# A four-layer graph network: a new order between layers 1 and 2, and the set-up of layers 3 and 4 moved into the layers before them

### What is the reference?

```python
# layer 1: pre-norm attention, 8 heads, and an MLP
x1 = x + softmax(q @ k.T / sqrt(32) + where(adj > 0, 0.1 * adj * adj, -inf)) @ v @ wo + bo   # q, k, v from ln(x)
x = x1 + gelu(ln(x1) @ w1 + b1) @ w2 + b2
# layer 2: masked attention, 8 heads, post-norm
x = ln(x + softmax(where(adj == 0, -inf, q @ k.T / sqrt(32))) @ v @ Wo + bo)
# layer 3: masked attention, one head of 256, post-norm
x = ln(x + softmax(where(adj == 0, -inf, (x @ Wq) @ (x @ Wk).T / 16)) @ (x @ Wv) @ Wo + bo)
# layer 4: mean of the neighbours per edge label 1..4, then a GRU cell and a norm
out = relu(concat(mean_d(x)) @ Wd.T + bd)
r = sigmoid(out @ Wri.T + bri + x @ Wrh.T + brh)
z = sigmoid(out @ Wzi.T + bzi + x @ Wzh.T + bzh)
n = tanh(out @ Wni.T + bni + r * (x @ Wnh.T + bnh))
x = ln((1 - z) * n + z * x)
```

### Which lines change?

1. `ORDERS_0_TO_1` is another list of the same work. Its core, ACT's part around the gelus of graph 15:

```diff
-        copy.16@16 exp.18@16 exp.19@16 gelu.0@15 exp.20@16 gelu.1@15 copy.18@16 exp.21@16 exp.22@16 gelu.2@15
-        raw.0@16 exp.23@16 gelu.3@15 copy.20@16 copy.21@16 exp.24@16 exp.25@16 gelu.4@15 exp.26@16 gelu.5@15
-        copy.23@16 exp.27@16 gelu.6@15 exp.28@16 fhia.0@17 gelu.7@15 fhia.1@17 copy.25@16 qhi.0@17 qhi.1@17
...
+        fhib.1@15 exp.18@16 copy.16@16 exp.19@16 copy.18@16 exp.20@16 exp.21@16 exp.22@16 gelu.0@15 freshhi.3@16
+        gelu.1@15 raw.0@16 gelu.2@15 gelu.3@15 gelu.4@15 gelu.5@15 copy.20@16 gelu.6@15 gelu.7@15 fhia.0@17
+        copy.21@16 exp.23@16 fhia.1@17 exp.24@16 exp.25@16 exp.26@16 copy.23@16 qhi.0@17 qhi.1@17 exp.27@16
```

2. `load_weights` is gone. Buffers of layers 1 and 2 that are free by then (`w1`, `w2`, `norm`, `adj`, `gelu`) become `Shared`; layer 4's weights and first inputs are `Late`. The weights of layer 3 are fetched and split inside layer 2, those of layer 4 inside layer 3, and the first two graphs' inputs of each are fetched before the seam:

```diff
-                for g in range(2 * graphs - STREAMS, 2 * graphs):
-                    stored.wait(sp, g, 16)
+                    if (k, g) == ("loadbias", graphs + 4):
+
+                        sp.wait_ge(fresh_lo, 4)
+                        for n in range(4):
+                            sp.dma_start(shared.fresh[n], w_third[n].rearrange("(t p) m -> p t m", p=P))\
+                                .then_inc(shared.fresh_loaded[n], 16)
+                    if (k, g) == ("loadbias", graphs + 14):
+                        sp.wait_ge(shared.fresh_lo, 4)
+                        for n in range(STREAMS):
+                            stored.wait(sp, graphs + n, 16)
+                            sp.dma_start(shared.x[n], rows(out[n])).then_inc(shared.x_loaded.of(n), 16)
+                            sp.dma_start(shared.edges[n], rows(no_edge[n])).then_inc(shared.bias_loaded.of(n), 16)
...
+                    if k == "raw" and i and graphs + 6 <= g < graphs + 10:
+                        n = g - graphs - 6
+                        act.wait_ge(shared.fresh_loaded[n], 16)
+                        act.activation(shared.halves[n][0], shared.fresh[n], ACT.Copy).then_inc(shared.fresh_hi, 1)
...
+                    if k == "loadx" and 3 <= g < 10:
+                        n = g - 3
+                        sp.dma_start(late.fresh[n], w_late[late.names[n]].rearrange("(t p) m -> p t m", p=P))\
+                            .then_inc(late.loaded[n], 16)
...
+                    if (k, g) == ("loadx", 14):
+                        sp.wait_ge(late.lo, len(late.names))
+                        for n in range(STREAMS):
+                            stored.wait(sp, n, 16)
+                            sp.dma_start(late.adj[n][:], rows(adj[n])).then_inc(late.adj_loaded.of(n), 16)
+                            sp.dma_start(late.hid_in[n][:], out_t[n].rearrange("(c p) n -> p c n", p=P))\
+                                .then_inc(late.hid_loaded.of(n), 16)
```

3. The products of layer 3's weights stand at the head of PE's and DVE's lists of layer 3, in place of a block of their own. The stores of the last graphs are no longer waited for before the barrier; layer 3 waits for them at `loadx`, layer 4 at `loadhid`, at its first `mask` and at its first `sigmoid`:

```diff
+                for f, (_, left, right) in enumerate(pairs):
+                    (lh, ll), (rh, rl) = shared.halves[left], shared.halves[right]
+                    for b in range(CT):
+                        for c in range(CT):
+                            mm = product(pe, bank[f][:, 2 + b, 0:D], (lh[:, c, b * P:(b + 1) * P], ll[:, c, b * P:(b + 1) * P]),
+                                         (rh[:, c], rl[:, c]), c == 0, c == CT - 1)
+                        mm.then_inc(multiplied, 1)
...
+                        shared.stored.wait(sp, graphs + g, 16)
...
-                for g in range(graphs - STREAMS, graphs):
-                    stored.wait(sp, g, 16)
```

More of the change, by code:

```diff
@@ new lines @@
+        v.0@16 turn.26@15 score.30@15 score.31@15 mix.5@15 score.0@16 turn.27@15 qk.2@16 turn.28@15 down.2@14
+        score.1@16 turn.29@15 score.2@16 turn.30@15 down.3@14 turn.31@15 score.3@16 turn.0@16 score.4@16
+        score.5@16 mix.6@15 spread.0@15 turn.1@16 qk.3@16 score.6@16 turn.2@16 mix.7@15 spread.1@15 score.7@16
+        turn.3@16 score.8@16 score.9@16 v.1@16 turn.4@16 score.10@16 turn.5@16 mix.0@16 turn.6@16 score.11@16
+        turn.7@16 project.0@15 turn.8@16 score.12@16 score.13@16 turn.9@16 project.1@15 score.14@16 turn.10@16
@@ new lines @@
+        turn.11@16 score.15@16 mix.1@16 score.16@16 score.17@16 turn.12@16 turn.13@16 mix.2@16 turn.14@16
+        score.18@16 turn.15@16 score.19@16 score.20@16 turnb.0@15 turnb.1@15 turn.16@16 mix.3@16 turn.17@16
+        score.21@16 score.22@16 turn.18@16 up.0@15 turn.19@16 score.23@16 score.24@16 turn.20@16 score.25@16
+        up.1@15 score.26@16 score.27@16 turn.21@16 up.2@15 up.3@15 up.4@15 up.5@15 up.6@15 up.7@15 turn.22@16
+        turna.0@17 mix.4@16 turna.1@17 score.28@16 down.0@15 turn.23@16 qk.0@17 turn.24@16 qk.1@17 turn.25@16
@@ new lines @@
+        turn.26@16 score.29@16 down.1@15 score.30@16 turn.27@16 v.0@17 score.31@16 turn.28@16 mix.5@16
+        turn.29@16 qk.2@17 turn.30@16 score.0@17 score.1@17 qk.3@17 turn.31@16 score.2@17 mix.6@16 mix.7@16
+        score.3@17 turn.0@17 score.4@17 score.5@17 turn.1@17 turn.2@17 down.2@15 score.6@17 score.7@17
+        score.8@17 turn.3@17 turn.4@17 down.3@15 score.9@17 turn.5@17 score.10@17 spread.0@16 turn.6@17 v.1@17
+        score.11@17 turn.7@17 score.12@17 turn.8@17 mix.0@17 turn.9@17 score.13@17 score.14@17 score.15@17
@@ new lines @@
+        turn.10@17 spread.1@16 turn.11@17 mix.1@17 turn.12@17 score.16@17 score.17@17 score.18@17 turn.13@17
+        mix.2@17 turn.14@17 project.0@16 turn.15@17 score.19@17 turna.0@18 turna.1@18 score.20@17 turn.16@17
+        turn.17@17 score.21@17 score.22@17 turn.18@17 qk.0@18 qk.1@18 turn.19@17 score.23@17 mix.3@17 turn.20@17
+        score.24@17 turn.21@17 score.25@17 score.26@17 turn.22@17 project.1@16 score.27@17 turn.23@17 mix.4@17
+        score.28@17 turn.24@17 turn.25@17 score.29@17 mix.5@17 score.30@17 turn.26@17 turn.27@17 score.31@17
@@ L195 @@
+        v.0@18 turn.28@17 qk.2@18 qk.3@18 score.0@18 score.1@18 score.2@18 turn.29@17 turn.30@17 mix.6@17
+        turn.31@17 score.3@18 score.4@18 spread.0@17 turn.0@18 score.5@18 mix.7@17 turn.1@18 score.6@18
+        turn.2@18 score.7@18 v.1@18 turn.3@18 score.8@18 score.9@18 turn.4@18 spread.1@17 turn.5@18 score.10@18
+        turn.6@18 mix.0@18 score.11@18 turn.7@18 score.12@18 turna.0@19 turn.8@18 turna.1@19 turn.9@18 mix.1@18
     """,
     "act": """
-        copy.0@15 mixhi.1@14 val.0@15 exp.3@15 copy.1@15 exp.4@15 qhi.3@15 freshhi.0@16 freshhi.1@16 exp.5@15
@@ L198 @@
[L198 to L202, removed]
@@ L223 @@
-        exp.23@18 exp.24@18 exp.25@18 copy.23@18 qhi.2@19 exp.26@18 copy.25@18 qhi.3@19 exp.27@18 copy.26@18
-        exp.28@18
+        freshhi.0@16 freshhi.1@16 exp.6@15 copy.3@15 exp.7@15 copy.5@15 exp.8@15 val.1@15 freshhi.2@16 exp.9@15
+        copy.6@15 exp.10@15 copy.8@15 exp.11@15 exp.12@15 copy.10@15 exp.13@15 copy.11@15 fhib.0@14 fhib.1@14
+        exp.14@15 copy.13@15 exp.15@15 exp.16@15 gelu.0@14 gelu.1@14 copy.15@15 gelu.2@14 gelu.3@14 gelu.4@14
+        gelu.5@14 copy.16@15 gelu.6@14 gelu.7@14 fhia.0@16 exp.17@15 exp.18@15 raw.0@15 fhia.1@16 exp.19@15
@@ new lines @@
+        exp.20@15 copy.18@15 qhi.0@16 exp.21@15 qhi.1@16 exp.22@15 copy.20@15 exp.23@15 copy.21@15 exp.24@15
+        exp.25@15 exp.26@15 copy.23@15 exp.27@15 copy.25@15 exp.28@15 val.0@16 copy.26@15 exp.29@15 exp.30@15
+        copy.28@15 exp.31@15 qhi.2@16 exp.0@16 copy.30@15 exp.1@16 wide.0@15 copy.31@15 exp.2@16 exp.3@16
+        copy.0@16 exp.4@16 mixhi.0@15 copy.1@16 qhi.3@16 exp.5@16 raw.1@15 copy.3@16 mixhi.1@15 exp.6@16
+        val.1@16 copy.5@16 exp.7@16 copy.6@16 exp.8@16 exp.9@16 exp.10@16 exp.11@16 copy.8@16 copy.10@16
@@ new lines @@
+        copy.31@16 exp.1@17 exp.2@17 qhi.2@17 copy.0@17 copy.1@17 qhi.3@17 exp.3@17 raw.1@16 exp.4@17 exp.5@17
+        copy.3@17 exp.6@17 wide.0@16 exp.7@17 copy.5@17 exp.8@17 copy.6@17 exp.9@17 val.1@17 exp.10@17
+        mixhi.0@16 exp.11@17 copy.8@17 exp.12@17 copy.10@17 exp.13@17 copy.11@17 exp.14@17 mixhi.1@16 exp.15@17
+        copy.13@17 exp.16@17 exp.17@17 exp.18@17 copy.15@17 fhia.0@18 fhia.1@18 copy.16@17 exp.19@17 exp.20@17
+        copy.18@17 qhi.0@18 exp.21@17 qhi.1@18 exp.22@17 copy.20@17 raw.0@17 copy.21@17 exp.23@17 exp.24@17
@@ L225 @@
+        exp.25@17 copy.23@17 exp.26@17 copy.25@17 exp.27@17 exp.28@17 copy.26@17 exp.29@17 exp.30@17 val.0@18
+        exp.31@17 copy.28@17 qhi.2@18 qhi.3@18 wide.0@17 copy.30@17 exp.0@18 exp.1@18 copy.31@17 copy.0@18
+        exp.2@18 exp.3@18 copy.1@18 exp.4@18 exp.5@18 exp.6@18 copy.3@18 raw.1@17 val.1@18 copy.5@18 exp.7@18
+        copy.6@18 exp.8@18 exp.9@18 fhia.0@19 exp.10@18 fhia.1@19
     """,
     "dve": """
-        mixlo.0@14 row.5@15 mixlo.1@14 copy.2@15 row.6@15 row.7@15 qlo.3@15 freshlo.0@16 freshlo.1@16 x1.0@14
@@ new lines @@
+        copy.7@15 row.11@15 row.12@15 row.13@15 copy.9@15 norm2.0@14 row.14@15 row.15@15 row.16@15 flob.0@14
+        flob.1@14 copy.12@15 row.17@15 copy.14@15 row.18@15 lo.0@14 row.19@15 lo.1@14 lo.2@14 lo.3@14 row.20@15
+        floa.0@16 floa.1@16 copy.17@15 row.21@15 row.22@15 sum.0@14 row.23@15 copy.19@15 qlo.0@16 qlo.1@16
+        row.24@15 row.25@15 row.26@15 copy.22@15 sum.1@14 row.27@15 copy.24@15 row.28@15 lo.4@14 lo.5@14
```

(160 more changed lines are left out.)

233 lines of the change are left out of this document (45 added, 188 removed).

### What does the profiler show before the change?

One profiled execution on the slowest core, in us unless ns is written; L12 is line 12 of the kernel. 1 busy time (PEld: TensorE's weight loads), 2 busy tenths in 40 slices (PEclk: granted clock), 3 DMA queues, 4 the chain that ended last, 5 costly groups with the idle time before them and its releaser, 6 DMA issues. The chain is left out here.

```text
span 3132.7 us, 68679 instructions
## 1 busy us (share of the span) xinstructions
PE 2941.0 (94%) x25104; PEld 2534.0 (81%) x25104; DVE 2273.6 (73%) x5399; ACT 1886.8 (60%) x3967; POOL 409.0 (13%) x414
## 2 busy tenths in 40 slices
PE   4899999999999997999999995999959999999997
PEld 4788888888888876888888884888848888888886
DVE  3888888888888864899999995555546667666674
ACT  3777777777777877899999994334422222222221
POOL 0111111211111110000000001011110111011010
PEclk8999999999999998999999997999979999999998
DMA  4433444333444432455555452112230110110110
GB/s 124 102 89 91 117 112 113 98 89 89 110 121 106 116 75 61 118 132 138 127 131 139 126 133 66 55 62 80 74 121 9 46 55 28 55 55 28 55 34 14
DMA packets 194391, 273.58 MB, mean 87 GB/s; under 512 B 22928, under 2 KB 103440, under 8 KB 194064
## 3 DMA queue, kind: packets, MB, share of 16 engines
q1 hardware_dynamic: 194064, 269.20, 32.0%
HBM read 92.95 MB, written 41.94 MB: 43 GB/s over the span
## 5 line engine op out<-in xcount | busy, mean ns | idle before, releaser
L1015 DVE CUSTOM_DVE_ANT_0 l_prob<-l_score_bank,l_bias 128x512 f32<-128x512 f32 x1024 | 687.1, 685 | 111.3 <-PE l_score_bank L804 51.7
L900 ACT ACTIVATE l_prob<-l_prob,l_low 128x512 f32<-128x512 f32 x1024 | 730.7, 717 | 54.2 <-DVE l_low L1015 53.0
L811 PE MATMUL l_turn_bank<-l_ident,l_prob 128*128 128x128 f32 x4096 | 607.0, 276 | 18.7 <-ACT l_probT L906 7.6
L811 PEld LDWEIGHTS l_turn_bank<-l_ident,l_prob 128*128 128x128 f32 x4096 | 480.5, 141 | 116.7 <-issue 31.9
L804 PE MATMUL l_score_bank<-l_stack 128*128 128x512 f32 x1024 | 429.9, 452 | 16.0 <-DMA l_stack<-l_parts 11.1
L906 ACT ACTIVATE l_probT<-l_turn_bank 128x512 f32<-128x512 f32 x640 | 377.0, 593 | 91.9 <-PE l_turn_bank L811 88.9
L1023 DVE COPY l_probT<-l_turn_bank 128x512 f32<-128x512 f32 x384 | 262.5, 684 | 50.4 <-PE l_turn_bank L811 50.2
L824 PE MATMUL l_mix_bank<-l_probT,l_value 128*32 128x128 f32 x8192 | 277.3, 276 | 2.6 <-ACT l_probT L906 2.6
L824 PEld LDWEIGHTS l_mix_bank<-l_probT,l_value 128*32 128x32 f32 x8192 | 208.5, 110 | 56.0 <-issue 49.1
L1524 PE MATMUL l_bank<-l_mapped_hi,l_mask 128*128 128x258 f32 x1024 | 239.8, 284 | 11.1 <-DVE l_mapped_lo L1618 6.4
L804 PEld LDWEIGHTS l_score_bank<-l_stack 128*128 128x128 f32 x1024 | 183.4, 191 | 47.1 <-issue 21.3
(11 more groups left out here) (284 smaller groups left out, 6901.4 us busy)
## 6 DMA issues: line engine op xcount, KB each, us to landing
l_stack<-l_parts SPq DMA_DIRECT2D x1024, 128.0 KB, 2.4
l_adj<-adj SPq DMA_DIRECT2D x32, 1024.0 KB, 6.4
l_x_sb<-x SPq DMA_DIRECT2D x48, 512.0 KB, 4.0
x<-l_xres SPq DMA_DIRECT2D x32, 512.0 KB, 3.0
l_bias<-no_edge SPq DMA_DIRECT2D x32, 512.0 KB, 4.9
no_edge<-l_edge SPq DMA_DIRECT2D x16, 512.0 KB, 7.5
x_t<-l_hid_t SPq DMA_DIRECT2D x16, 512.0 KB, 2.8
l_hid_in<-x_t SPq DMA_DIRECT2D x16, 512.0 KB, 7.2
```

The lines of the kernel that those rows point to most:

```text
L811: mm = pe.transpose(turn_bank[:, n % 2, b * P:(b + 1) * P], prob[:, n % 4, b * P:(b + 1) * P], ident[:])
L900: act.activation(prob[:, n % 4], prob[:, n % 4], ACT.Exp, bias=low[s][:, column(i):column(i) + 1], scale=-1.0, accum_out=total[s][:, colum ...
L1015: dve.tensor_tensor_reduce(prob[:, n % 4], score_bank[:, n % SCORES], edges(g)[:, q], -HEAD_SCALE, 3e38, ALU.add, ALU.min, low[s][:, colum ...
```

### How fast was the old version?

| | |
|---|---|
| time, median of 3 runs | 3136.2 us (3133.56 to 3139.17) |
| profiled execution: its time, its span | 3134.77 us, 3132.7 us |
| mean granted PE clock | 0.978 |
| busy share of the span: PE, PEld, DVE, ACT, POOL | 94%, 81%, 73%, 60%, 13% |
| loads of an ACT function table, 1100 to 1260 us | 11 at L951 (gelu), 11 at L900 (exp) |
| layer 1 to layer 2 | about 1100 to 1260 us |
| seam into layer 3, into layer 4 | about 1921 to 1950 us, 2308 to 2340 us |

### What was expected?

The prediction took TensorE (PE), busy for 94% of the span, to bound the kernel inside the layers. Its terms, 27 + 16 + 15 - 1 = 57 us, gave 3079 us, between 3060 and 3102.

### Did it help?

Faster: a run takes 2.5% less time than it did.

The changed kernel takes 3058.9 us (median of 4 runs, 3056.1 to 3060.0), the kernel before 3135.2 us beside it: ratio 0.9753, 95% interval 0.9737 to 0.9770. The profiled execution has a span of 3057.1 us and a mean PE clock of 0.986.

The account below looks back on a forecast made before the run.

Parts of the forecast that it names:

- the turn-over: From layer 1 to layer 2: 20 table loads, about 26 us of ACT, go; 15 us taken as the gain.
- the seam into layer 3: In front of layer 3: weight products and barrier stand directly behind the last store, so x's first turn starts 16 us earlier.
- the seam into layer 4: Before layer 4's first transposition: PE's 31.75 us idle shrinks to an estimated 5 us, so 27 us go.
- The cost inside the layers: Splits moved into layers 2 and 3 cost the engines there about 1 us net on the path.
- The way to slower: Turn-over: eight gelus in a row hold back exps, PE stops at four graphs; end near 3145 us; slower given 0.04.

### Why was the prediction right in its direction and 19 us short?

**What made the kernel faster.** TensorE stood still or ran at a low clock in three places, and the change closes all three: the turn-over from layer 1 to layer 2 gave 42 to 43 us (the new list put alone into the kernel before took it from 3137.3 to 3094.2 us), the seam into layer 3 gave 15.4 us and the seam into layer 4 gave 24.8 us (read from the start of the first turn and of the first transposition in both traces). About 4 us more come inside layers 3 and 4, for which no cause was looked for, and 11.6 us are lost again where transfers go out in bunches; the lead at the end is 75.6 us. The seams were not put in alone, but the sum fits: the list alone leaves 33 us of the 76.3 us to the rest of the change, and the parts behind the turn-over make 15.4 + 24.8 + 4.3 - 11.6 = 32.9 us.

**The turn-over, the step that failed.** The prediction read 25.3 of 40 us PE busy in 1180 to 1220 us, said that PE could regain no more than the 15 us idle there, 5 us of clock and 4 us near 1100, 24 us in all, and took 15 without saying why so much less. It measured 42 to 43. The mechanism was seen, its size was not: the bound was drawn around two windows, and the shortage comes in pieces from 1100 to 1340. Over 1080 to 1420 us PE idles 340 - 310.23 = 29.8 us, and the clock of 0.91, 0.84 and 0.73 in three of the windows of 20 us is worth at most 20 x (0.09 + 0.16 + 0.27) = 10.4 us more. The new list alone leaves 2.2 us idle in the 300 us that hold about the same work and a clock of 1.00: at most 27.6 + 10.4 = 38 of the 42 us; the last 4 us these windows don't show.

**Why the list gave it.** The cause named, exps that split the runs of gelus and so cost a table load each way, is real: with six exps put back among the gelus in the changed kernel's ACT list, and nothing else, 12 of the 20 loads are back and it took 3075.5 instead of 3058.9 us. That is 1.2 to 1.4 us per load, the exps' own time ahead of the gelus included. It is not all. With the gelus brought together in the old list, all 20 loads are gone and with them PE's 16.8 us of waiting for gelu, and the kernel gained 18 of the 43 us, while other waits of PE grew. The rest, 15 to 25 us, is left to the placing of the other work: PE's other waits in the stretch, some 12 us before, fall to 1.6 us with the new list. Which of the moves does this was not taken apart.

The Trainium skill, page "ScalarE: Activation LUTs", section "What ACT_TABLE_LOAD costs", gives 1283 ns for the load, as the trace has it, and about 2.66 us for a switch with its drain. The trace shows no drain: a load starts within 0.02 us of the end of ACT's last instruction, and the next instruction within 0.02 us of the load's end, so a switch takes 1.3 us of ACT (lines in the last section); the measurement decides.

**The seams, right.** For layer 3, 16 us were forecast and 15.4 came: PE idles 8.1 us in place of 18.1 and 5.2 us, the weight products follow the barrier, and the turn of x follows them at once. For layer 4, 27 us were forecast and 24.8 came: the idle time left was put at 5 us and is 6.93, since DVE runs its gate biases, its ones and the low halves of the features, 3.2 us, ahead of the cast that PE waits for.

**The cost inside the layers, too small.** The prediction put the splits and transfers moved into the layers at 1 us. In layer 2, whose graphs count from 16 to 31, 11.6 us are lost at the two places where four transfers go out in a row: 4.3 us near graph 19 at layer 3's weights, 7.3 us within graph 29 at its first inputs. The prediction priced the splits on ACT and DVE and left out the queue: SP issues the stack transfers that feed the scores behind these. At the inputs PE waited 3.8 us for one and then had a granted clock of 0.56 to 0.59 for 8 us.

With the four inputs sent one per graph the kernel took 3056.4 us, not clear of 3058.9, but its lead over the kernel before fell by 3.1 instead of 7.4 us from graph 28 to graph 31. With the weights sent one per graph too it took 3050.0 us. Of these 8.8 us, some 3 were there ahead of either group. The loss at graph 19 shrank from 4.3 to 0.8 us, but all but 0.9 us of that gain was lost again by graph 28, when PE waited longer for exps; from graph 28 to graph 31 the lead fell by 1.1 us. So the bunch of inputs is shown to cost 4 to 6 us. For the weights the bunch explains the loss at graph 19, but most of it came back later when they went one by one, and the cause of that stays open. The Trainium skill, page "DMA: Bandwidth & Descriptors", section "Queues, rings and completion order", says that on each DMA engine descriptors are consumed in ring order; the trace is in line with it, with the score product 3.78 us late behind four transfers of 512 KB. As the DMA engines were full then (share 1.00), it doesn't tell waiting in order from sharing them.

**The way to slower** that was named, eight gelus in a row holding back the exps, did not come: with the new list alone PE waits 1.6 us in the whole turn-over. That the time came within 1.1 us of the range is luck: the turn-over gave 27 us more than forecast and the cost inside the layers took 10.6 us more, and the two errors partly cancel.

### What carries over to other kernels?

When an engine is short of work around a change of phase, bound what a better order can give by its idle time and lost clock over the whole stretch, until its busy share is back at its steady level, not by the worst windows. Weights and inputs of the next phase can be fetched and split inside the one before, and the seam then costs little more than the barrier and the first dependent chain (7 and 8 us of PE idle time here, where 32 and 23 us lay before). But every prefetch here goes into the same queue as the transfers that the running phase needs next. Sent in pieces, one per iteration, it made PE wait for no transfer; look at the whole stretch behind it, though, for what was gained at one place can be lost again a few iterations on.

### What did the runs show of the hardware?

A stop of PE costs more than itself: at graph 29 PE was without work for 2.9 of 4 us, and in the next 8 us the granted clock was 0.56 and 0.59, mostly the lower of its two levels (1.2 and 2.4 GHz), so that a wait of 3.8 us became a loss of 7.3. The same shows in the turn-over, where the windows with little PE work have clocks of 0.84 and 0.73 before and 1.00 after.

A table load on ACT, 1283 ns in the trace, cost the kernel 1.2 to 1.4 us each, with the exps that were moved along with it, although ACT is busy for only 60% of the span: in the turn-over PE's fixed list stood at a product that waits for a gelu behind the load. A switch takes ACT no longer than the load itself (timeline of the kernel before):

```profile
1196.36 0.69 ACT L951 ACTIVATE l_gelu<-l_dense,l_b 128x512 f32<-128x512 f32 x1
1197.06 1.28 ACT L900 ACT_TABLE_LOAD   x1
1198.36 0.72 ACT L900 ACTIVATE l_prob<-l_prob,l_low 128x512 f32<-128x512 f32 x1
```
